# Block-sparse attention with its maxima computed half a pair of heads ahead, its heads merged inside the last pair, and the MLP weights split one stage earlier

**Profile.** The page is one execution under the profiler, slowest core; times in us unless marked ns, Lnnn a source line. Parts: engine busy times, 40 slices in busy tenths (PEclk is TensorE's granted clock), DMA queues, the critical chain, the costliest instruction groups (busy, mean ns, idle before and its releaser), DMA issues. The chain is left out here.

```text
span 1976.9 us, 35187 instructions
## 1 busy us (share of the span) xinstructions
PE 1696.3 (86%) x12990; PEld 1392.4 (70%) x12990; DVE 1197.7 (61%) x2634; ACT 879.5 (44%) x1734; POOL 631.1 (32%) x636
## 2 busy tenths in 40 slices
PE   5869999999996568979999859959995399999991
PEld 4667666666664337858888725549994399999991
DVE  4558777777751666746555458756764655656543
ACT  2301666666776135433333246544441044444433
POOL 1340021221023346547777513223330112333111
PEclk9989999999998569999999979979998599999995
DMA  5795233334301781023444331010114113433214
GB/s 183 268 164 78 61 76 74 76 74 90 78 15 23 238 284 48 33 62 67 72 72 73 44 131 64 1 45 22 44 65 162 35 15 109 124 93 90 78 15 171
DMA packets 141798, 173.80 MB, mean 88 GB/s; under 512 B 72298, under 2 KB 108608, under 8 KB 141632
## 3 DMA queue, kind: packets, MB, share of 16 engines
q1 hardware_dynamic: 102400, 116.06, 19.5%
q0 software_dynamic: 32128, 51.82, 12.6%
q10 hardware_dynamic: 7104, 3.67, 1.3%
HBM read 109.20 MB, written 65.54 MB: 88 GB/s over the span
## 5 line engine op out<-in xcount | busy, mean ns | idle before, releaser
L592 DVE TENSOR_REDUCE att_neg_max<-att_m_ps 128x1 f32<-128x320 f32 x496 | 231.9, 486 | 118.9 <-PE att_m_ps L410 108.2
L1763 PE MATMUL silu_h_ps<-silu_xT,silu_w_part 128*128 128x320 f32 x1536 | 236.7, 313 | 0.9 <-DVE silu_xT L1859 0.9
L1763 PEld LDWEIGHTS silu_h_ps<-silu_xT,silu_w_part 128*128 128x128 f32 x1536 | 227.1, 189 | 2.1 <-DVE silu_xT L1859 1.3
L410 PE MATMUL att_m_ps<-att_k,att_q 96*128 96x384 f32 x496 | 209.9, 432 | 8.4 <-DMA att_k<-qk 2.2
L410 PEld LDWEIGHTS att_m_ps<-att_k,att_q 96*128 96x128 f32 x496 | 93.4, 188 | 98.2 <-DVE att_neg_max L592 68.1
L1728 POOL DMA_INDIRECT summed<-silu_y,all_table x40 | 63.3, 1584 | 256.2 <-DVE silu_y L1899 148.5
L1489 POOL DMA_INDIRECT part<-gelu_y,all_table x72 | 118.5, 1646 | 60.1 <-DVE gelu_y L1610 51.9
L557 ACT ACTIVATE att_prob_f<-att_b_ps 128x1024 f32<-128x1024 f32 x64 | 65.5, 1023 | 157.8 <-PE att_b_ps L434 157.8
L1775 PE MATMUL silu_y_ps<-silu_w_part,silu_h_part 128*128 128x256 f32 x960 | 116.5, 283 | 2.2 <-DVE silu_w_part L1875 2.2
L1775 PEld LDWEIGHTS silu_y_ps<-silu_w_part,silu_h_part 128*128 128x128 f32 x960 | 115.9, 192 | 2.5 <-DVE silu_w_part L1875 2.5
L1518 PE MATMUL gelu_h_ps<-gelu_wu_part,gelu_xT 128*128 x402 | 110.1, 409 | 2.6 <-DVE gelu_wu_part L1617 2.5
(11 more groups left out here) (317 smaller groups left out, 4031.1 us busy)
## 6 DMA issues: line engine op xcount, KB each, us to landing
experts_w<-in_dram SPq DMA_DIRECT2D x24, 1024.0 KB, 8.5
qk<-qkv_part POOLq DMA_DIRECT2D x32, 512.0 KB, 3.4
att_k<-qk SPq DMA_DIRECT2D x192, 64.0 KB, 2.3
att_q<-qk SPq DMA_DIRECT2D x168, 64.0 KB, 3.0
v<-qkv_v POOLq DMA_DIRECT2D x8, 544.0 KB, 5.0
att_v<-v SPq DMA_DIRECT2D x8, 544.0 KB, 4.1
qkv_x<-in_dram SPq DMA_DIRECT2D x8, 512.0 KB, 6.3
merge_c<-context SPq DMA_DIRECT2D x8, 512.0 KB, 5.1
```

Of the source, the lines that this page charges most:

```text
L410: nc.tensor.matmul(bank[:, 0:2 * LOCAL].rearrange("p (a n) -> p a n", a=2), q[b][0:MROW, x, :], local_and_global(b, x), start=True, stop=T ...
L592: ins = nc.vector.tensor_reduce(neg_max[p % 2][:, x:x + 1], m_ps[u % 2][:, 0:LOCAL + 2 * BLK], AX.X, ALU.max, negate=True)
L1763: mm = nc.tensor.matmul(h_ps[u % 2][a][:, :], w12_part[f % RING][wp][:, a, k, :], xT[s][xp][:, k, rows], start=(i == 0), stop=(i == 3 * KD ...
```

**Old kernel.**

| what | value |
|---|---|
| median of three runs | 1975.4 us |
| the profiled execution's own time | 1978.74 us |
| span of its trace | 1976.9 us |
| TensorE matmuls busy | 1696.3 us (86%), 12990 instructions |
| VectorE busy | 1197.7 us (61%), 2634 instructions |
| ScalarE busy | 879.5 us (44%), 1734 instructions |
| GpSimd busy | 631.1 us (32%), 636 instructions |
| mean granted TensorE clock | 0.923 of full speed |

**Computes.**

```python
# 16 heads of 16 numbers, 64 blocks of 64 tokens
first_ctx = attend(qb[:, :, 0], k, v)                  # blocks 0 and 63 see every key
band = concat([first_band, inner, last_band])          # the others: block 0, three blocks around them, block 63
aw = softmax(band)
mid_ctx = aw[..., wn:4*wn] @ exp_v + aw[..., :wn] @ vb[0] + aw[..., -wn:] @ vb[-1]

x = _layernorm(x + _L0_attn_ref(x, ...))               # attend, merge_heads
x = _layernorm(x + _L0_ffn_ref(x, ...))                # route, experts_gelu
x = _layernorm(x + _L1_attn_ref(x, ...))               # mix_tokens, mix_channels
x = _layernorm(x + _L1_ffn_ref(x, ...))                # route, experts_silu

# the second half of _L1_attn_ref
h = leaky_relu(_rms(x) @ Wfc.T, negative_slope=0.5)
x = x + mlp_scale[None, None, :] * (h * h @ Wmlp.T)
```

**Patch.** In `attend`, the loop has 8 x 24 steps. The maxima run 12 steps ahead of the scores instead of a round; each pair takes its 16 band steps first and the 8 full steps last. The row of maxima goes in five parts, each with a small transpose, a copy and a DMA of its own. Each of the 17 results of a pair is transposed on TensorE at once and copied into a tile `context` of tokens by features. During the last pair, the division by the sums, the addition of the hidden states and the statistics of the norm run on VectorE and GpSimd; behind the last step come the roots, the normalisation shared by three engines, the transposes into `xT` and the two stores. `merge_heads` is gone, and so are the unused products. Token tiles are now shifted by one block of 64, so `mix_tokens` loads its rows in pieces. `mix_tokens` also loads the MLP weights, scales and splits them with ScalarE and GpSimd, and `mix_channels` starts without that work. `experts_gelu` places some tiles in the room of `xT`.

```diff
-def attend(nc, qk_d, v_d, ident, ctx_d, sums_d):
+def attend(nc, qk_d, v_d, hs, ident, out_d, also_d, xT):
...
-    LEAD = 4
+    LEAD = 12
+    TOTAL = PAIRS * STEPS
...
-            for n in range(STEPS):
-                kinds = "bbbb" if LEAD <= n < LEAD + FULL else "bcb"
...
+            kinds = ["bbb"] * 4 + ["bbbb"] * 8 + ["bbc"] * 8 + ["bbcc", "ccc", "ccc", ""]
+            steps, known, turned = [], 0, 0
+            for own in kinds:
+                units = []
+                if turned < 4 and known >= min(PB * (turned + 1), NBLK - 2):
+                    units.append(("t", turned))
+                    turned += 1
...
+            steps[-1].append(("t", 4))
...
-        def steps():
-
-            for r in range(PAIRS + 1):
-                for i in range(STEPS):
-                    yield r if r < PAIRS else None, r - 1 if r > 0 else None, i
...
+        MULTIPLY_AT = {n: n + 8 for n in range(BY_POOL, DB)}
+        MEASURE_AT = [12, 13, 14, 14] + [n + 11 for n in range(4, DB + 1)]
...
+        NORM_BY = {"dve": (1, 4, 7, 10), "pool": (2, 5, 8, 11, 14), "act": (0, 3, 6, 9, 12, 13, 15, 16)}
...
+            def turn_out(w):
+                if w is None:
+                    return
+                pe.wait_ge(o_out, w + 1)
+                nc.tensor.transpose(o_ps[:, (1 + w % 2) * P:(2 + w % 2) * P], raw[w % 2][:, :], ident[:, :]).then_inc(out_turned, 1)
...
+            def turn_rows(n):
...
+                for f in range(KD):
+                    for j in range(width(n)):
+                        mm = nc.tensor.transpose(m_ps[n % 2][:, (2 * f + j) * P:(2 * f + j + 1) * P],
+                                                 rows[:, tiles.start + j, f * P:(f + 1) * P], ident[:, :])
+                mm.then_inc(row_turned, 1)
...
-            def idle_products(n):
-
-                for _ in range(n):
-                    nc.tensor.matmul(g_ps[:, 0, :], ident[:, :], ident[:, :], start=True, stop=True)
-
-            idle_products(36)
...
+            for g in range(TOTAL):
+                ms = maxima_of(g)
+                units = len(M[ms[1]]) if ms is not None else 0
+                for at in range(max(units, 3)):
+                    if at < units:
+                        maxima(*ms, at)
+                    if at < 3:
+                        scores(g, at)
+                if g > 0:
+
+                    results_read(g - 1)
+                    turn_out(finished(g - 2))
+                    values(g - 1)
...
+            for n in range(OUTS):
+                turn_rows(n)
...
+                out(g - 2)
+                w = finished(g - 3)
+                if w is not None and w % 2 == 1:
+                    dve.wait_ge(pv_done, g - 1)
+                    keep(dve, nc.vector.tensor_copy, w)
...
+                    nc.gpsimd.tensor_tensor(rows[:, t, :], scaled[t % 2][:, :], hidden[n % 2][:, j, :], ALU.add).then_inc(added, 1)
...
-def merge_heads(nc, hs, ctx_d, sums_d, ident, out_d, also_d, xT):
...
-                    sp.dma_start(half[g % BS][:, :, :], scratch_rows(part_d[a * T:(a + 1) * T, :], g)).then_inc(base_in[g % BS], 16)
+                    of = [scratch_rows(part_d[a * T:(a + 1) * T, :], i) for i in range(NGRP)]
+                    own = GT if g < NGRP - 1 else GT - 1
+                    pieces = [(high, slice(0, own), of[g][low, 0:own, :]), (low, slice(1, GT), of[g][high, 0:GT - 1, :])]
...
+                if g in (1, 4):
+                    part, of = (wf_part, wf) if g == 1 else (wm_part, wm)
+                    pool.wait_ge(later_high, 1 if g == 1 else 2)
+                    nc.gpsimd.tensor_tensor(part[1][:, :, :], of, part[0][:, :, :].bitcast(F32), ALU.subtract).then_inc(later_low, 1)
...
+                if g == 1:
+                    act.wait_ge(later_in, 32)
+                    nc.scalar.copy(wf_part[0][:, :, :], wf).then_inc(later_high, 1)
...
-            for i, (part, whole) in enumerate(((wf_part, wf), (wm_part, wm))):
-                dve.wait_ge(w_high, i + 1)
-                nc.vector.tensor_tensor(part[1][:, :, :], whole, part[0][:, :, :].bitcast(F32),
-                                        ALU.subtract).then_inc(w_low, 1)
...
-                merge_heads(nc, hidden, context, prob_sums, ident, rows[0], part[T:2 * T, :], xT)
```

More of the change, by code:

```diff
@@ L258, in attend @@
         chunk_max = [m.sb(f"chunk_max{i}", [P, 2, 8]) for i in range(2)]
-        max_row = m.sb("max_row", [NBLK, P], F32R)
+        max_row = [m.sb(f"max_row{i}", [PB, P], F32R) for i in range(2)]
         prob_f = [m.sb(f"prob_f{i}", [P, 8, P]) for i in range(2)]
@@ L357, in load_values @@
                 sp.dma_start(v[p % 2][:, :, :], v_d[p]).then_inc(v_in, 16)
[L359 to L373, removed]
+            load_globals(0)
+            for c in range(CHUNKS):
+                load_keys(0, c)
+            load_values(0)
+            sp.wait_ge(kg_in, 96)
+            load_globals(1)
+            for c in range(CHUNKS):
+                sp.wait_ge(qk_in[c], 192)
+                load_keys(1, c)
+                sp.wait_ge(cleared[1], c + 1)
+                load_queries(sp, 1, c)
+            sp.wait_ge(v_in, 16)
+            load_values(1)
             for p in range(2, PAIRS):
@@ L389, in _, with load_hidden @@
                 load_values(p)
+            def load_hidden(n):
+                if n >= 2:
+                    sp.wait_ge(added, before(n - 1))
+                to = hidden[n % 2]
+                if n < DB:
+                    first = BLK + 2 * n * P
+                    sp.dma_start(to[:, 0:width(n), :], hs[first:first + width(n) * P, :].rearrange("(n p) d -> p n d", p=P)
+                                 ).then_inc(hidden_in[n % 2], 16)
+                else:
+                    sp.dma_start(to[0:BLK, 0, :], hs[0:BLK, :]).then_inc(hidden_in[n % 2], 16)
+                    sp.dma_start(to[BLK:P, 0, :], hs[T - BLK:T, :]).then_inc(hidden_in[n % 2], 16)
+            for n in range(OUTS):
+                load_hidden(n)
+            for g in range(NGRP):
+                for n in range(2 * g, 2 * g + 2 if g < NGRP - 1 else OUTS):
+                    sp.wait_ge(normed[NORMED[n][0]], NORMED[n][1])
+                for to in (out_d, also_d):
+                    sp.dma_start(scratch_rows(to, g), rows[:, GT * g:GT * (g + 1), :]).then_inc(stored, 16)
+            sp.wait_ge(stored, 16 * 2 * NGRP)
         @block.tensor
@@ L418, in keys, with row_there @@
                 return k[b][0:ROWS, l * BLK:(l + 2) * BLK]
[L420 to L429, removed]
+            def row_there(e, h):
+                r = PARTS * e + h
+                pe.wait_ge(row_in[r % 2], 16 * (r // 2 + 1))
@@ L457, in scores, with results_read, values @@
                     mm.then_inc(s_done, 1)
[L459 to L465, removed]
+            def results_read(g):
+                if results(g - 1) > 0:
+                    pe.wait_ge(o_out, results(g - 1))
+                for w in range(max(results(g - 2) - 2, 0), results(g - 2)):
+                    kept(pe, w)
+            def values(g):
+                e, i = divmod(g, STEPS)
+                b, x = e % 2, i % 2
+                pe.wait_ge(exp_done, g + 1)
+                if i == 0:
+                    pe.wait_ge(v_in, 16 * (e + 1))
                 def take(j, x0, x1, tile, source, start, stop):
@@ L518, in _ @@
             pe.wait_ge(padded, 2)
+            pe.wait_ge(o_cleared, 1)
             for n in range(LEAD):
[L520 to L539, removed]
@@ L540, in _ @@
-            values(*last)
+                for at in range(len(M[n])):
+                    maxima(0, n, at)
+            for g in range(TOTAL):
[6 more added lines that the diff above has]
+                        scores(g, at)
+                if g > 0:
+                    results_read(g - 1)
+                    turn_out(finished(g - 2))
+                    values(g - 1)
@@ L542, in _ @@
+            results_read(TOTAL - 1)
+            values(TOTAL - 1)
+            turn_out(finished(TOTAL - 1))
+            for n in range(OUTS):
+                turn_rows(n)
         @block.scalar
@@ L547, in _, with roots, normalise, keep_even @@
             act.wait_ge(probs_cleared, 1)
[L548 to L552, removed]
+            def roots(first, stop):
+                tiles = slice(tiles_of(first).start, tiles_of(stop - 1).stop)
+                act.wait_ge(eps_set, 1)
+                act.wait_ge(aggregated, tiles.stop)
+                nc.scalar.activation(std[:, tiles], mean_var[:, tiles, 1], ACT.Sqrt, bias=eps[:, 0:1]).then_inc(std_done, 1)
+            def normalise(n):
+                act.wait_ge(shift_done, max(n - FIRST_ROOTS + 2, 1))
+                tiles = tiles_of(n)
+                for t in range(tiles.start, tiles.stop):
+                    ins = nc.scalar.activation(rows[:, t, :], rows[:, t, :], ACT.Identity,
+                                               bias=shift[:, t:t + 1], scale=inv[:, t:t + 1])
+                ins.then_inc(normed["act"], 1)
```

(116 more changed lines are left out.)

494 lines of the change are left out of this document (238 added, 256 removed).

**Predicted.** In attention, TensorE was taken to bound steps with maxima, ScalarE scores alone, VectorE maxima alone. Attention +12, merging -52, MLP -15 and mixer +3 gave -52, or 1923 us; forecast 1920 us, range 1888 to 1950.

**Outcome.** Run time went down by 0.86%.

The changed kernel took 1958.4 us in the median (1957.25 to 1959.98, four runs), against 1975.1 us for the kernel before beside it: a ratio of 0.9914, 95% interval 0.9897 to 0.9931. It is faster by 17 us (0.9%), an interval clear of 1, but not by the 55 us of the forecast, and it lies outside the forecast's range.

The account below looks back on a forecast made before the run.

Parts of the forecast that it names:

- the merging stage goes and little comes in its place: Between last score and router, about 88 us: roots, normalisation, 66 transposes and 8.4 MB of stores remain, about 36; saves 52 us.
- the MLP stage: Around 1300 us TensorE does little at clock 0.50 while VectorE splits weights; about 15 us go.
- transposes as the only new cost of a step, and partly hidden: In attention, 17 result and four small transposes a pair, 0.2 us each, partly within waits, add about 25 us over eight pairs.
- The forecast's own way to end slower: Copy, transpose and copy in every band step: 0.45 us more in each of 192 steps, about 1984 us; slower: chance 0.05.
- twelve more steps that carry maxima: In the attention loop, twelve more steps take 2.42 us with maxima instead of 2.0 with scores alone, adding 5 us.
- 34 fewer units ahead of the first scores: Before the first scores, some 34 fewer units of maxima run ahead at 0.53 us each, so 18 us go.
- the last pair: End of the attention loop: 8 us longer, 5 from twelve steps with maxima and 3 from its transposes.
- the start: Start to the first exponential: 18 us shorter, as 34 units of 0.53 us no longer run ahead.
- The half clock that the forecast feared: At attention's beginning, without the unused products, a few of its first us may pass at the half clock.
- the mixer: In the mixer stage, loads in pieces and 15 us more of GpSimd work cost 3 us.

**Why the prediction was wrong.**

**The main cause of the measured outcome.** The attention loop pays back two thirds of what the change wins elsewhere. The change saves 48.4 us behind attention (from the last product with the values to the router, 86.4 to 38.0 us), 27.1 us ahead of the first exponential (187.3 to 160.2) and 14.4 us in the MLP stage (220.0 to 205.6). It pays 58.8 us of that back inside the loop (seven periods, each from one pair's first exponential to the next one's, 402.7 to 442.7 us; the last pair 38.5 to 57.3), where the forecast had 30, and 11.2 us in the mixer (150.8 to 161.9), where it had 3. So 90 us are won and 70 lost, and the traces differ by 19 us, the medians by 17.

**Right: the merging stage goes and little comes in its place.** The forecast was 52 us, 48.4 were measured. With the divisions, additions and statistics moved from the last pair to behind its last step, that stretch grew from 38.0 to 68.4 us and the kernel took 1983.0 us, more than the 1975 us before: doing this work beside the last pair is what makes the change pay.

**Right: the MLP stage.** The forecast was 15 us, 14.4 were measured; with the weights' work put back the stage took 220.2 us, its old duration.

**The step that failed first: transposes as the only new cost of a step, and partly hidden.** The forecast gave 17 transposes of results and four small ones a pair 25 us in all, about 3.1 us a pair. A steady pair grew by 4.8 us, from 58.2 to 63.0. With the transposes of results left out it took 60.2: they cost 2.8 us a pair, 0.16 us each, so their price was estimated well (0.2). What the forecast had no term for are the other 2.0 us. Of these, 1.4 lie in the 16 band steps, most of it in the three steps whose maxima hold two or three 512-column stretches (2.81, 2.97 and 2.76 us, where the band steps at these places took 2.42 to 2.47 before). VectorE is busy there for 2.4 to 2.5 us of the changed kernel's 2.8 to 3.1. The other 0.6 lie in the eight full steps, two of which hold a part of the maxima's row. Putting the parts later in their step lengthened the period from 63.0 to 64.1 us. Spreading the stretches gave 0.9 us back in those three steps, but the step that closes the row then waited 1.28 us for it, and the period was 63.5. How the 2.0 us divide between the parts' own work, the waits around them and the crowded stretches stays open. The forecast's own way to end slower, 0.45 us more in each step through the chain of copy, transpose and copy, did not come: the 4.8 us are 0.20 us a step.

The Trainium skill, TensorE: Matmul & The Clock Gate, Part 4 (PE-mode transpose), gives about 275 ns for a 128x128 bf16 transpose in one kernel, and a modelled 173 ns of SBUF access latency as the larger part of it. The float32 ones here show 0.28 us as duration, close to that. Removing one gave back 0.16 us, so the duration in the row was not the price.

**A miscount on both ends of the loop.** The forecast had twelve more steps that carry maxima and 34 fewer units ahead of the first scores. But the old loop ran its maxima not 24 but 28 steps ahead (a round and the old LEAD of 4 in the diff): behind the 78 units of its first pair came 12 of the next before the first scores. So 16 steps more carry maxima, and 46 fewer units go ahead. Four of the 16 are in the last of the seven periods, which took 54.5 us before, with its last four steps at 1.70 to 1.79 us, and 63.4 in the changed kernel: some 3.7 us of the loop's loss. With the 14 us of the 2.0 a pair, the 19.2 of the transposes and these 3.7, some 3 us of the 40 are left, and 1.4 of them are the first period (64.4 us), begun at the half clock.

**The second step that failed: the last pair.** The forecast took 2.0 us for a step of scores alone, from a stretch in which ScalarE was busy 19.73 of 20 us, and so 5 us for 12 steps that now carry maxima, plus 3 for the last pair's share of the transposes. The steps of the last pair before, timeline of ScalarE:

```profile
599.80 0.60 ACT L564 ACTIVATE att_prob_g<-att_g_ps 128x512 f32<-128x512 f32 x1
600.29 0.59 ACT L567 ACTIVATE att_prob_b<-att_b_ps 128x512 f32<-128x512 f32 x1
600.89 0.38 ACT L570 ACTIVATE att_prob_b<-att_b_ps 64x256 f32<-64x256 f32 x1
601.28 0.38 ACT L571 ACTIVATE att_prob_b<-att_b_ps 64x256 f32<-64x256 f32 x1
601.56 0.58 ACT L564 ACTIVATE att_prob_g<-att_g_ps 128x512 f32<-128x512 f32 x1
```

A band step alone took 1.75 us, not 2.0, although its four rows add up to 1.95, since they overlap; the stretch's own row says as much, with 46 instructions of ScalarE in 20 us, four to a step. A full step alone took 1.26 us, and the whole pair 38.5 us and not the 48 of 24 x 2.0. With maxima beside them the band steps of the changed kernel take 2.64 us, so twelve of them cost 12 x 0.89 = 10.7 us. Another 5.3 us come from the merging beside them, for which the forecast had no term: with it moved away the pair fell from 57.3 to 52.0 us. VectorE waits in its order for GpSimd (10.5 us between 634 and 661 us), does the merging's reciprocals and statistics, and hands TensorE's results on late; after that idling TensorE's granted clock is 0.50 for 5 us, where it stays at 1.00 with the merging moved away. The remaining 2.8 us are in the twelve steps that carry no maxima but still their transposes. The Trainium skill, Perfetto Trace Analysis, Per-instruction lifecycle, states that VectorE, ScalarE and GpSimd are strictly first in, first out. The trace agrees: VectorE stood 1.51 us for an addition of GpSimd, then worked on statistics from 642.05 to 643.9 us, and the copies behind them, at 643.86 and 644.03 us, were what TensorE had waited 2.06 us for.

**Too low: the start.** The forecast counted 34 units of 0.53 us, 18 us; 27.1 us were won. In the traces 91 products for maxima start ahead of the first scores before, and 45 in the changed kernel: 46 fewer. The first scores start at 159.46 us and not at 185.85, so a unit was worth 0.57 us; of the 38 instructions of VectorE from which the forecast had 0.53, only 35 begin the reduction of a unit. In the old kernel the scores start right behind a unit, with no wait between:

```profile
185.57 0.44 PE L410 MATMUL att_m_ps<-att_k,att_q 96*128 96x384 f32 x1
185.85 0.28 PE L434 MATMUL att_b_ps<-att_q,att_k 97*128 97x256 f32 x1
```

The half clock that the forecast feared came, without a visible effect on the start: the granted clock was 0.50 until 160 us and beyond, but with the unused products put back, at 0.97 (120 to 140 us) and 0.83 (140 to 160 us), the first scores started at 159.8 instead of 159.5 us and the kernel took 1957.9 us. Both kernels waited there for the same load of queries, 1.41 us and 4.88 us, until 149.7 and 150.0 us.

**Too low: the mixer.** The forecast was 3 us. With the weights' load and work taken out of it again the mixer took 154.1 us. So 7.8 us are that work of GpSimd and ScalarE, a multiply of 4.58 us on GpSimd among it, in streams that also prepare what TensorE needs. The other 3.4 us are put down to the 12 pieces in place of 4 transfers before its first product, which no run takes back alone; that product came 15.2 us behind the stage's start and not 13.1. GpSimd was busy some 30% of the stage before, and the forecast priced 15 us more of its work and the pieces at 3 us together. Moving the weights won 14.4 us and cost 7.8.

**What to carry to other kernels.**

A stage hidden beside a loop is paid for in the loop, here with 5.3 us for the 30.4 it saved behind it: count every step that gets a new instruction on the bounding engine, and every step in which a new order puts the longest units together. Count from the code how many steps run ahead, a lead within the loop included. Size a step from the distance between two starts of the same instruction in that very stretch, not from busy time. A long operation put on an engine that is 30% busy can still delay what is behind it in that engine's order, as the 4.58 us multiply did here, and the price is read from who waits for that engine, not from its busy share.

**What the runs showed of the hardware that was not expected.**

Twice the granted clock bought nothing where a load came later: TensorE, at 0.50 in one kernel and at 1.00 in the other until the wait, went on at 149.7 and 150.0 us, when the queries had landed, and the first scores differed by 0.3 us. Gaps in the last pair cost clock as well: after 2.12 us of work in 5, TensorE was granted 0.50 for the next 5 us, and with the transposes of the first seven pairs' results left out, where the clock stayed at 0.50 from 635 us on, the last pair took 62.8 us and not 57.3. Rows of consecutive activations on ScalarE overlap: in the last pair before, four rows that add up to 1.95 us (0.60, 0.59, 0.38, 0.38) repeated every 1.75 us.
